# New step durations, landing times and ranking numbers behind a statically ordered four-layer graph kernel

## What was changed

It replaces numbers only. Durations of eleven kinds of step become longer (the products on TensorE and GpSimd's coefficients), a score step gets a time until its result that differs from its time on the engine, nearly all landing times become later, and all ranking numbers are new. The steps, their dependences, the instructions in them and the order of the loads stay; the order in which each engine walks the steps is computed from the numbers.

```diff
@@ -48,21 +48,21 @@
 
 
 
-STEPS = {"stats": ("D", 982), "coef": ("G", 1277), "norm": ("A", 986), "turn": ("P", 434), "hi": ("A", 478),
-         "lo": ("D", 602), "proj": ("P", 1300), "vals": ("A", 478), "sdp": ("P", 752), "sd": ("D", 300),
+STEPS = {"stats": ("D", 982), "coef": ("G", 1597), "norm": ("A", 986), "turn": ("P", 434), "hi": ("A", 478),
+         "lo": ("D", 602), "proj": ("P", 1470), "vals": ("A", 478), "sdp": ("P", 850), "sd": ("D", 300),
          "dst": ("P", 216), "edge": ("D", 800), "leak": ("A", 520), "logit": ("D", 680), "prob": ("A", 986),
          "pturn": ("P", 434), "pvals": ("A", 478), "rinv": ("D", 81), "mix": ("P", 1725), "x0": ("D", 884),
          "pnorm": ("D", 769), "expo": ("A", 478), "elu": ("D", 1099), "ehi": ("A", 520),
          "elo": ("G", 1374), "elast": ("D", 670), "eturn": ("P", 434), "eT": ("D", 602),
          "up": ("P", 1725), "relu": ("A", 716), "gb": ("G", 2748, 1374), "down": ("P", 1725), "ysum": ("D", 694),
-         "gain": ("G", 1374), "x1": ("D", 694), "msg": ("P", 2589), "mhi": ("A", 528), "mlo": ("D", 670),
-         "self": ("D", 884), "nbr": ("P", 870), "x2": ("D", 694), "q": ("P", 1306), "k": ("P", 1306),
-         "v": ("P", 1306), "qs": ("A", 716), "qlo": ("D", 784), "ks": ("D", 784), "klo": ("D", 954),
-         "vs": ("A", 478), "score": ("P", 646), "smax": ("D", 686), "sprob": ("A", 986), "spturn": ("P", 434),
+         "gain": ("G", 1374), "x1": ("D", 694), "msg": ("P", 2860), "mhi": ("A", 528), "mlo": ("D", 670),
+         "self": ("D", 884), "nbr": ("P", 1020), "x2": ("D", 694), "q": ("P", 1530), "k": ("P", 1460),
+         "v": ("P", 1560), "qs": ("A", 716), "qlo": ("D", 784), "ks": ("D", 784), "klo": ("D", 954),
+         "vs": ("A", 478), "score": ("P", 690, 900), "smax": ("D", 686), "sprob": ("A", 986), "spturn": ("P", 434),
          "spvals": ("A", 478), "smix": ("P", 479), "onorm": ("D", 620), "oturn": ("P", 434), "oT": ("A", 478),
          "wo": ("P", 1725), "done": ("D", 602)}
-LONG_STEPS = {("rinv", GATS): (666,), ("proj", 5): (5220,), ("vals", 0): (528,), ("vals", 5): (528,), ("rinv", 0): (314,),
-              ("expo", H1): (716,), ("elu", H1): (1548,), ("coef", LN2): (2651, 1277), ("coef", LN3): (2651, 1277)}
+LONG_STEPS = {("rinv", GATS): (666,), ("proj", 5): (5790,), ("vals", 0): (528,), ("vals", 5): (528,), ("rinv", 0): (314,),
+              ("expo", H1): (716,), ("elu", H1): (1548,), ("coef", LN2): (2971, 1597), ("coef", LN3): (2971, 1597)}
 
 
 HOP = {"PA": 220, "PD": 289, "PG": 224, "AD": 152, "AP": 262, "AG": 170, "DP": 256, "DA": 135, "DG": 155,
@@ -84,30 +84,30 @@
              "bvo": 861, "lo5": 1225}
 STEPS.update({name: (e, SET_TIMES[name]) for e in SET_STEPS for name, _ in SET_STEPS[e]})
 
-ARRIVE = {"adjf": 4050, "split0": 4780, "dots0": 5510, "bob": 8180, "split1": 16300, "dots1": 19220, "split5": 22860,
-          "dots5": 22860, "bias": 26130}
-ARRIVE_TURN = (4050, 8180, 9020, 9750, 10480, 11930, 11930, 12660)
-ARRIVE_X = (3320, 6230, 6960, 13390)
+ARRIVE = {"adjf": 4300, "split0": 12020, "dots0": 12020, "bob": 15200, "split1": 27100, "dots1": 29500, "split5": 34500,
+          "dots5": 34500, "bias": 40400}
+ARRIVE_TURN = (4300, 15200, 15900, 16600, 17700, 20000, 20000, 21400)
+ARRIVE_X = (3320, 12800, 14800, 24200)
 
 ISSUE = {"P": 2, "A": 0, "D": 0, "G": 0}
 
 
-FAVOUR = (0, 558512, -116344, -1212)
-URGENT = {"relu": 2010963, "norm": 1852180, "score": 1756731, "x0": 1587505, "pturn": 1271927, "smix": 972569,
-          "k": 945707, "mlo": 868538, "klo": 814104, "ehi": 778966, "vs": 762975, "pvals": 741008,
-          "leak": 719527, "x1": 639547, "turn": 553328, "sd": 533989, "done": 523335, "eturn": 510831,
-          "qs": 492468, "self": 416287, "pnorm": 295694, "v": 293750, "elast": 271108, "elo": 244160,
-          "prob": 214324, "coef": 211638, "expo": 188849, "mix": 174720, "spturn": 131742, "vals": 117597,
-          "msg": 106064, "oturn": 19620, "rinv": -12812, "x2": -35336, "edge": -37673, "lo": -44737,
-          "sdp": -57146, "stats": -72078, "eT": -132853, "nbr": -138129, "qlo": -142651, "down": -185836,
-          "dst": -190231, "up": -207078, "elu": -242687, "q": -389234, "logit": -428211, "hi": -434211,
-          "ks": -515393, "oT": -533127, "smax": -549461, "mhi": -634818, "ysum": -712707, "spvals": -786751,
-          "sprob": -984412, "onorm": -1038279, "wo": -1071252, "proj": -1183896, "gain": -1410876,
-          "gb": -1541588}
-SET_FAVOUR = {"mask": 1558445, "lo5": 537456, "bvo": 534926, "split5": 366958, "whi": 365641, "split0": 78017,
-              "bias": 37434, "cols5": -220090, "dots1": -415846, "dots0": -486910, "adjf": -524790,
-              "wturn": -556671, "bob": -787012, "lo0": -808140, "dots5": -823042, "lo1": -862371,
-              "split1": -922774, "wlo": -1070377}
+FAVOUR = (-1726098, 6022748, 2041240, 2084467)
+URGENT = {"norm": 31932257, "stats": 27919506, "pvals": 21430038, "gain": 20894660, "mhi": 20544322,
+          "smax": 19293011, "elo": 15002715, "self": 14929643, "hi": 14244288, "x1": 13728005, "klo": 12392466,
+          "gb": 11229657, "rinv": 10994499, "spturn": 10699111, "relu": 9401011, "nbr": 8981524, "ks": 8120998,
+          "mlo": 8006749, "sd": 7504347, "vals": 6737190, "qs": 4786496, "eT": 4000383, "down": 3699371,
+          "sdp": 2749319, "turn": 2548246, "dst": 2368008, "pnorm": 2182548, "pturn": 1753995, "expo": 145714,
+          "edge": -46367, "logit": -405841, "elast": -579237, "up": -595333, "score": -976518, "x2": -1471117,
+          "ehi": -1934599, "elu": -2330464, "prob": -3055743, "q": -3477402, "oT": -3683322, "v": -4873313,
+          "onorm": -5025710, "lo": -5082733, "smix": -5370666, "oturn": -5400332, "k": -5530878, "leak": -6385131,
+          "vs": -7080562, "coef": -8202821, "eturn": -8716673, "mix": -9152336, "qlo": -11767248, "done": -12114142,
+          "proj": -13139531, "x0": -13143626, "msg": -13541227, "spvals": -14100971, "wo": -15170672,
+          "ysum": -21531037, "sprob": -22595312}
+SET_FAVOUR = {"whi": 23287891, "mask": 13680839, "wlo": 6864730, "lo0": 2404257, "bvo": 1992758, "bob": -554553,
+              "lo1": -1524241, "dots0": -2188999, "cols5": -2714290, "lo5": -5194677, "split0": -5733986,
+              "bias": -7439185, "adjf": -9363906, "dots1": -9840986, "split5": -11564457, "dots5": -12338011,
+              "wturn": -13538904, "split1": -17261643}
 
 
 def times(step):
```

## The computation

```python
h = relu(layernorm(x)); x = x + gat(h, adj, W, a_src, a_dst)             # one head, leaky 0.2
h = relu(layernorm(x)); x = x + gat4_gat_ffn_layernorm(h, adj, ...)      # 4 heads, elu, output GAT, elu, FFN, layernorm
h = relu(layernorm(x)); x = x + (deg * (h @ Wi.T + b) + adj @ (h @ Wj.T))
h = relu(layernorm(x)); x = x + attention8(h, adj, Wq, Wk, Wv, Wo, ...)  # 8 heads of 32, masked
# x: (32, 256, 256) float32, adj: (256, 256) int32
# a gat: softmax over masked leaky(e_src + e_dst), times the projected values
```

## Baseline

| | |
|---|---|
| time, median of 3 runs | 284.63 us (284.43 to 285.93) |
| profiled execution, slowest of 8 cores | span 281.8 us (cores 276.1 to 281.8) |
| TensorE busy | 246.4 us, 87% of the span |
| VectorE busy | 200.8 us, 71% |
| ScalarE busy | 185.4 us, 66% |
| GpSimd busy | 86.7 us, 31% |
| share of the chain that ended last | TensorE 47%, VectorE 19%, ScalarE 8%, DMA 4%, GpSimd 4% |

### Profiler output for the unedited kernel

The page is one execution under the profiler, slowest core; times in us unless marked ns, Lnnn a source line. Parts: engine busy times, 40 slices in busy tenths (PEclk is TensorE's granted clock), DMA queues, the critical chain, the costliest instruction groups (busy, mean ns, idle before and its releaser), DMA issues.

```text
span 281.8 us, 5321 instructions; the slowest of 8 cores (276.1 to 281.8 us)
## 1 busy us (share of the span) xinstructions
PE 246.4 (87%) x1729; PEld 212.4 (75%) x1729; DVE 200.8 (71%) x684; ACT 185.4 (66%) x484; POOL 86.7 (31%) x160
## 2 busy tenths in 40 slices
PE   1095888699999778999999997999989999999985
PEld 1084776488888567999889976998777998888763
DVE  1285699989999999998774587869677665445342
ACT  1264896454988878778734564466767767889850
POOL 3041149502024241222674456575333300000000
PEclk9999899889999999999999999999999999999999
DMA  5899830000000000000000000000000000010012
GB/s 134 184 247 337 177 79 0 1 3 0 0 0 3 0 0 3 1 0 2 0 0 2 1 0 2 1 0 2 1 3 0 2 0 2 2 40 2 0 40 74
DMA packets 8247, 9.52 MB, mean 34 GB/s; under 512 B 536, under 2 KB 7708, under 8 KB 8092
## 3 DMA queue, kind: packets, MB, share of 16 engines
q1 hardware_dynamic: 8220, 9.18, 12.2%
HBM read 8.13 MB, written 1.05 MB: 33 GB/s over the span
## 4 chain that ended last, share of the span: by engine, by line
PE 47%; DVE 19%; issue 8%; ACT 8%; DMA 4%; DVEq 4%; SPq 4%; POOL 4%; POOLq 1%; ACTq 0%
PE bankA L1145 8%; PE bankB L1332 7%; PE bankB L1145 7%; PE bankB L1230 6%; PE bankA L1350 4%; DMA X<-in_x 4%; DVE LG L944 4%; SPq L545 3%; DVE LG L935 3%; PE bankB L1370 3%; PE bankB L1243 2%; DVE EL L814 2%; PE bankA L1265 2%; ACT PR L727 2%; DVE PR L981 2%
## 5 line engine op out<-in xcount | busy, mean ns | idle before, releaser
L748 ACT ACTIVATE PT<-bankB 128x512 f32<-128x512 f32 x48 | 26.9, 596 | 12.8 <-PE bankB L1230 12.7
L646 POOL TENSOR_TENSOR QK<-EL,ER 128x256 fp32r<-128x256 f32 x24 | 19.6, 839 | 43.5 <-ACT ER L769 43.5
L1230 PE MATMUL bankB<-ident,PR 128*128 128x128 f32 x192 | 27.5, 278 | 3.9 <-ACT PR L727 1.9
L727 ACT ACTIVATE PR<-LG,NMX 128x256 f32<-128x256 f32 x48 | 23.9, 504 | 6.4 <-DVE NMX L944 6.4
L1230 PEld LDWEIGHTS bankB<-ident,PR 128*128 128x128 f32 x192 | 21.1, 141 | 7.8 <-ACT PR L727 2.4
L944 DVE CUSTOM_DVE_ANT_0 LG<-LG,LK 128x256 f32<-128x256 f32 x48 | 23.5, 532 | 1.0 <-ACT LK L719 0.8
L1332 PE MATMUL bankB<-QK 32*128 32x256 f32 x192 | 24.1, 293 | 0.1
L1332 PEld LDWEIGHTS bankB<-QK 32*128 32x128 f32 x192 | 20.1, 184 | 4.2 <-issue 3.5
L696 ACT ACTIVATE HN<-X,NMR,RS 128x256 f32<-128x256 f32 x32 | 17.5, 594 | 8.3 <-POOL NMR L615 8.1
L610 POOL TENSOR_TENSOR NM<-zero,MV 128x2 f32<-128x2 f32 x20 | 4.6, 231 | 56.4 <-DVE MV L904 56.4
L1083 DVE CUSTOM_DVE_ANT_0 LK<-bankB,mask 128x256 f32<-128x256 f32 x32 | 12.0, 422 | 10.7 <-PE bankB L1332 10.4
(11 more groups left out here) (225 smaller groups left out, 763.2 us busy)
## 6 DMA issues: line engine op xcount, KB each, us to landing
X<-in_x SPq DMA_DIRECT2D x4, 256.0 KB, 10.4
ET<-in_L_gnn_W_heads SPq DMA_DIRECT2D x4, 256.0 KB, 8.4
ET<-in_L_gnn_a_heads SPq DMA_DIRECT2D x1, 1024.0 KB, 12.9
ET<-in_L_gnn_W_out SPq DMA_DIRECT2D x1, 1024.0 KB, 13.4
out_dram<-ET SPq DMA_DIRECT2D x4, 256.0 KB, 2.2
VAL<-in_L_gnn_W SPq DMA_DIRECT2D x1, 512.0 KB, 9.6
LK<-in_adj SPq DMA_DIRECT2D x1, 256.0 KB, 2.9
VAL<-in_L_gnn_W SPq DMA_DIRECT2D x1, 256.0 KB, 4.2
```

The source lines that it names most:

```text
L646: ins = pool.tensor_tensor(EQ[s][:, c * H1 + e, :], EL[s][:, c, :], ER[s][:, e * K + c, :].bitcast(f32), ALU.subtract)
L727: ins = act.activation(PR[s][:, t, :], LG[s][:, t, :], ACT.Exp, bias=NMX[s][:, t:t + 1], scale=-1.0, accum_out=SUM[g % 2][s][:, t:t + 1])
L748: act.activation(PT[s][:, :, :], two(bank), ACT.Copy).then_inc(pvals_up[s], 1)
L1230: last = pe.transpose(bank[:, j * N + t * P:j * N + (t + 1) * P], PR[s][:, t, j * P:(j + 1) * P], ident[:, :])
```

## On the chip

Slower: a run takes 2.0% more time than it did.

The changed kernel takes 291.17 us (median of 4 runs, 289.49 to 292.11); the kernel before, timed beside it, took 284.67 us. The ratio is 1.020, with a 95% interval of 1.014 to 1.026: slower by 2.0%. Every ratio, interval and mean over runs leaves out the executions in which a die ran slower at a lower clock or that took over 1.5% more than the fastest of their kernel.

What follows compares the result with a forecast made beforehand. TensorE, busy 246.4 of 281.8 us, was taken as the bound. About 4, 1.5 and 1 us of idle won back, less about 1 for VectorE collisions, net 5.5 us, gave 279.2 us, range 273 to 286.

Steps and rivals of the forecast that it cites:

- the frame of the sum: Whole kernel: no instruction is added or removed, so the 35.4 us of idle TensorE is all another order can win.
- A second step: VectorE's early waits return as TensorE idle: about 4 us back of 9.5 at 20 to 60, 1.5 of 4.6 later.
- The old landing times: Loads, early: table has slot 3's x at 13.39 us, chain 24.18; VectorE stood 7.3 us for rows, 6.1 for x.
- the old step durations were short: Projection 5: 5.8 us a step against 5.22 in the table, which undercounts TensorE by 2.9 us a slot, 11.7 in all.
- The way to the other side: Tail: slots end together or VectorE's backlog stays; 4 us more idle, no early gain, gives 288.5 us; slower had chance 0.20.

## Afterwards

### Why the prediction was wrong

The prediction was 279.2 us (273 to 286), faster, by 5.5 us of TensorE idle time won back; measured were 291.17 us against 284.67, slower by 2.0%.

**What failed is the frame of the sum: TensorE's busy time was taken as fixed, and only its idle time as what another order can change.** The prediction said that no instruction is added or removed, so that the 35.4 us of idle TensorE were all that is at stake. The same 1729 matmuls took 12.2 us longer on the slowest core (258.6 against 246.4 us) and 8.4 us longer on the mean core. Idle time fell, by 3.7 us on the slowest core and 0.7 on the mean.

**A second step failed inside that frame: that VectorE's early waits for loads come back as TensorE idle time.** The sum had 4 us of it back between 20 and 60 us, 1.5 between 90 and 120 and 1 at the end. On the mean core VectorE's waits for loads were halved (10.4 to 5.1 us), yet TensorE's idle time went only from 7.5 to 7.1, from 4.3 to 4.2 and from 4.5 to 3.6. It had been read from core 4, the slowest, which idled 9.5 us between 20 and 60 where the mean core idled 7.5.

**The main cause is how TensorE's small attention steps are grouped.** In the changed kernel scores (6 matmuls on 32 rows) and mixes (8 matmuls into 32 columns) took 5.1 us longer from start to start, of a mean loss of 7.7. Three mixes in a row cost 1.03 us, where one alone costs 0.56; three score steps cost 1.60 us on three different quarters of the rows and 2.34 on one. The new table gives a score step a flat 690 ns and a mix 479, so the ranking derived from it could not see this. It is shown by the kernel before with eleven single steps moved in TensorE's queue and nothing else: 288.74 us, slower by 1.5% (0.7 to 2.3), at unchanged clock and idle time. With only the first 400 of 826 steps new and the old order behind them, that is with the old attention layer, the mean core's span over the runs was 281.7 us, where the changed kernel has 286.3 and the kernel before 279.1: 4.6 us of the loss lie in the late part. Putting like steps together in the changed kernel took it from 2.0% slower to 1.2%, with intervals that overlap.

**The second cause is the new front.** With only the first 200 of 826 steps in the new order the kernel was 0.8% slower (0.3 to 1.3), and the granted clock fell below full at 40 to 60 and 90 to 120 us as in the changed kernel: 6.3 us of clock lost a core against 2.6 before. With the first 400 steps new it was 0.3% slower (-0.1 to 0.8), with 5.1 us lost. These runs tie most of the falls to the front, though one core of eight fell between 90 and 120 us under the old front too, in the kernel with eleven steps moved. That the falls make the front's price follows by elimination, not from a run of its own: away from them the same 101 TensorE steps between 20 and 150 us took 102.8 us before and 103.3 with the first 200 steps new, and idle time did not grow (33.0 and 32.6 us). The page "TensorE: Matmul & The Clock Gate" of the Trainium skill, in "What's actually happening", says that the gate sets the clock by how busy the engine has lately been; no run here took a fall away alone, and what in the new front brings them stays open. The two slowest cores of the changed kernel (290.3 and 290.0 us, the other six 283.4 to 288.1) are the two on which the clock fell again after 240 us.

**What was right.** The old landing times were far too early (slot 3's x at 13.39 us in the table, 24.18 in the trace), and with later ones VectorE stood less at loads that had not landed: its two waits went from 7.3 and 6.1 us to 1.8 and 3.4 on the slowest core of each, and slot 3's first projection started at 34.4 us in place of 39.2 (core 6). But the head start did not last: the first output projection (projection 5) started at 111.2 us in place of 108.3. About 2.5 us of these 2.9 are three more steps that stand ahead of it in TensorE's queue; the lead of 4.8 us was gone all the same. With the first 200 steps new and the same steps ahead of it as before, it started at 110.8. Part of the waiting had moved: TensorE's queue now stood at a transpose until a load of bias rows landed, 5.2 us on the mean core where it was 0.1. And with shorter waits VectorE still worked 2.6 us longer in all (203.4 against 200.8 us) and TensorE at a lower clock.

**That the old step durations were short was right, and beside the point.** The forecast put the whole step at 5.8 us, by a half of 2.90 us, against 5.22 in the old table; a half took 2.89 us after. With the new table under the old ranking numbers the kernel took 313.38 us, slower by 10%: truer durations alone did not make a better order.

**The way to the other side that was named happened in its first half only.** It was that slots end together, with 4 us more idle in the tail. They did end closer together: the last TensorE steps of the four slots lie within 10 us of each other, where they lay within 30.5. But from 260 us on TensorE idled 3.5 us on the slowest core (it was 4.5); the tail was dense and still slow.

### What to carry to other kernels

A static order changes what TensorE's work costs, not only when it waits: before counting idle time, compare in the timeline what the same matmuls take from start to start when alone, in a run of their kind, and on other rows or columns of the array. A table of flat durations can't see this, so a ranking tuned to it may give away runs of like steps that are worth time; a duration that depends on the neighbouring step would see it, though none was tried here. Read idle time on all cores, not on the slowest alone: here it had 2 us more than the mean where the forecast looked. When tables and ranking change together, test each alone, and set the granted clock of every core beside the busy time before explaining it.

### What the runs showed of the hardware

- Score steps of 6 matmuls with 32 rows: 0.91 us alone; three in a row 1.60 us on three quarters of the rows, 1.82 where the third is on the quarter of the first, 2.34 on one quarter.
- Mix steps of 8 matmuls with 32 columns: 0.56 us alone, 1.03 us for three in a row. Steps of 4 transposes: 0.59 us alone, 1.36 to 1.56 for three in a row; here neighbours win less.
- The clock can fall late after a change that is long past: with the old order restored from step 200 on, all eight cores fell between 90 and 120 us (0.94), where none did in the kernel before.
